# Second attention of a transformer block: expert choice, first projections and packing moved between slots

## What was changed

- Turned rows: both transposes of the next sequence's rows stand in slot 0 (were 0 and 1).
- The query projections 0 and 1 stand in slot 3 (were 4 and 5), behind the first cross scores and ahead of the second and of the softmax transposes of slot 4.
- The choice of experts stands in slot 12 (was 13).
- Slot 18 of every fourth round makes only the first part of the table (`jumps`) and packs one sequence; the next round packs the other three in slot 15 and makes the rest of the table in slot 19. For the last four sequences all is done in the last round.
- GpSimd's waits go by the last front use up to a slot, and by two counts of `packed` per group.

```diff
--- before.py
+++ after.py
@@ -1579,9 +1579,13 @@
              [("g", i) for i in range(DT)])
     NF = len(FRONT)
 
-    FRONT_SLOT = (0, 1, 4, 5, 6, 7, 8, 9, 10, 11, 12, 13, 14, 15, 16, 17, 18, 19)
+    FRONT_SLOT = (0, 0, 3, 3, 6, 7, 8, 9, 10, 11, 12, 13, 14, 15, 16, 17, 18, 19)
     FRONT_AT = {e: [i for i in range(NF) if FRONT_SLOT[i] == e] for e in FRONT_SLOT}
     NSLOT = 4 + NP
+
+    def front_by(e):
+
+        return max(i for i in range(NF) if FRONT_SLOT[i] <= e)
 
 
     ROUTE_AT = {6: ("rT0", "rT1"), 8: ("rL",), 16: ("rX",)}
@@ -1615,7 +1619,7 @@
     NXR = 2
     NG = nseq // BATCH
     C_SLOT = (3, 4, 6, 7)
-    MOMENT_SLOT, RLOG_SLOT, SCALE_SLOT, GROUP_SLOT, CHOOSE_SLOT, PLACE_SLOT, TABLE_SLOT = 15, 1, 2, 10, 13, 17, 18
+    MOMENT_SLOT, RLOG_SLOT, SCALE_SLOT, GROUP_SLOT, CHOOSE_SLOT, PLACE_SLOT, TABLE_SLOT, PACK_SLOT, REST_SLOT = 15, 1, 2, 10, 12, 17, 18, 15, 19
     RES_SLOT = 8
     GATHER_PAIRS, LAST_SLOT = range(4, 12), (9, 12, 15, 18)
     PAIR_OF = (range(0, 2), range(2, TOP_K))
@@ -1796,7 +1800,7 @@
 
                 def scatter(s, b, ks):
                     if b == 0 and ks[0] == 0:
-                        pool.wait_ge(packed, s // BATCH + 1)
+                        pool.wait_ge(packed, 2 * (s // BATCH) + 1 + (s % BATCH > 0))
                         if s in (LAST - 2, LAST - 1):
                             pool.wait_ge(yg_loaded[LAST - 1 - s], 16)
                         else:
@@ -1812,7 +1816,7 @@
                     for e in range(NSLOT):
                         if e in GATHER_PAIRS and 2 <= s + 3 < nseq:
                             i = e - GATHER_PAIRS[0]
-                            pool.wait_ge(f_done, filled(s + 1, FRONT_AT[e][0]))
+                            pool.wait_ge(f_done, filled(s + 1, front_by(e)))
                             gather(s + 3, i // 2, PAIR_OF[i % 2])
                         if e == RES_SLOT and front:
                             at_least(pool, c_step, PICKS * (s + 1))
@@ -2093,7 +2097,7 @@
                     step(nc.vector.tensor_reduce(pickf[:, w].rearrange("p (b k) -> p b k", b=TB), prod[:], AX.X, ALU.add))
                     seen()
                     
-                def table(n):
+                def jumps(n):
                     dve.wait_ge(f_dve, emptied(USE_NO[BATCH * (n + 1) - 1, "rX"]))
                     step(nc.vector.tensor_tensor(nt[:], cnt[:], regs0[:], ALU.subtract))
                     seen()
@@ -2103,9 +2107,12 @@
                     seen()
                     step(nc.vector.tensor_copy(nt[:], cti[:]))
                     seen()
+                    step(nc.vector.tensor_scalar(jump[:], nt[:], float(P), float(REGION), ALU.mult, ALU.subtract))
+                    seen()
+
+                def table(n):
                     step(nc.vector.tensor_tensor(tmp16, tri16[:], nt[:].unsqueeze(1).to_broadcast([P, EXPERTS, EXPERTS]),
                                                  ALU.mult))
-                    step(nc.vector.tensor_scalar(jump[:], nt[:], float(P), float(REGION), ALU.mult, ALU.subtract))
                     seen()
                     step(nc.vector.tensor_reduce(end[:], tmp16, AX.X, ALU.add))
                     seen()
@@ -2117,29 +2124,34 @@
                     nc.vector.tensor_scalar(wofi[:, n], et[:], float(EXPERTS - 1), float(WE), ALU.min, ALU.mult
                                             ).then_inc(table_done, 1)
 
-                def pack(n):
-
-                    w = slice(n * BATCH * PICKS, (n + 1) * BATCH * PICKS)
-                    shape = [P, 2 * PICKS, EXPERTS - 1]
-                    for i in range(2):
-                        half = slice((BATCH * n + 2 * i) * PICKS, (BATCH * n + 2 * i + 2) * PICKS)
-                        step(nc.vector.tensor_tensor(past, pickf[:, half].unsqueeze(2).to_broadcast(shape),
-                                                     regs0[:, 1:].unsqueeze(1).to_broadcast(shape), ALU.is_ge))
-                        seen()
-                        step(nc.vector.tensor_tensor(past, past, jump[:, 0:EXPERTS - 1].unsqueeze(1).to_broadcast(shape), ALU.mult))
-                        seen()
-                        step(nc.vector.tensor_reduce(moved[:, 2 * i * PICKS:2 * (i + 1) * PICKS], past, AX.X, ALU.add))
-                        seen()
-                    step(nc.vector.tensor_tensor(posi, pickf[:, w], moved[:], ALU.add))
-                    seen()
-
-                    step(nc.vector.tensor_scalar(posb, posi, 7, STEP - 1, ALU.arith_shift_right, ALU.bitwise_and))
-                    step(nc.vector.tensor_scalar(posc, posi, P - 1, 2, ALU.bitwise_and, ALU.logical_shift_left))
-                    seen()
-                    step(nc.vector.tensor_scalar(posi, posi, -STEP * P, None, ALU.bitwise_and))
-                    step(nc.vector.tensor_tensor(posc, posc, posb, ALU.add))
-                    seen()
-                    nc.vector.tensor_tensor(picks[:, w], posc, posi, ALU.add).then_inc(packed, 1)
+                def pack(s, count, last=True):
+
+                    m = count * PICKS
+                    w = slice(s * PICKS, s * PICKS + m)
+                    shape = [P, m, EXPERTS - 1]
+                    over, far = past[:, 0:m], moved[:, 0:m]
+                    pi, pb, pc = posi[:, 0:m], posb[:, 0:m], posc[:, 0:m]
+                    step(nc.vector.tensor_tensor(over, pickf[:, w].unsqueeze(2).to_broadcast(shape),
+                                                 regs0[:, 1:].unsqueeze(1).to_broadcast(shape), ALU.is_ge))
+                    seen()
+                    step(nc.vector.tensor_tensor(over, over, jump[:, 0:EXPERTS - 1].unsqueeze(1).to_broadcast(shape), ALU.mult))
+                    seen()
+                    step(nc.vector.tensor_reduce(far, over, AX.X, ALU.add))
+                    seen()
+                    step(nc.vector.tensor_tensor(pi, pickf[:, w], far, ALU.add))
+                    seen()
+
+                    step(nc.vector.tensor_scalar(pb, pi, 7, STEP - 1, ALU.arith_shift_right, ALU.bitwise_and))
+                    step(nc.vector.tensor_scalar(pc, pi, P - 1, 2, ALU.bitwise_and, ALU.logical_shift_left))
+                    seen()
+                    step(nc.vector.tensor_scalar(pi, pi, -STEP * P, None, ALU.bitwise_and))
+                    step(nc.vector.tensor_tensor(pc, pc, pb, ALU.add))
+                    seen()
+                    ins = nc.vector.tensor_tensor(picks[:, w], pc, pi, ALU.add)
+                    if last:
+                        ins.then_inc(packed, 1)
+                    else:
+                        step(ins)
 
                 def statistics(s, par):
                     at_least(dve, c_step, PICKS * s)
@@ -2250,8 +2262,17 @@
                             place(s - 1)
                             weigh(s - 1)
                         if s >= 1 and e == TABLE_SLOT and s % BATCH == 0:
+                            jumps(s // BATCH - 1)
+                            pack(s - BATCH, 1)
+                        if s > BATCH and e == PACK_SLOT and s % BATCH == 1:
+                            pack(s - BATCH, 1, False)
+                            pack(s - BATCH + 1, 2)
+                        if s > BATCH and e == REST_SLOT and s % BATCH == 1:
                             table(s // BATCH - 1)
-                            pack(s // BATCH - 1)
+                        if s == nseq and e == NSLOT - 1:
+                            pack(s - BATCH + 1, 1, False)
+                            pack(s - BATCH + 2, 2)
+                            table(NG - 1)
                         if core and e == MOMENT_SLOT:
                             moments(s)
                         if s >= 1 and e == SCALE_SLOT:
```

## The program it belongs to

```
x = x + attn_a(layernorm(x))
x = x + ffn(layernorm(x))
x = x + attn_b(layernorm(x))    # the change lies here
x = x + ffn(layernorm(x))       # its routing is worked out during attn_b

def attn_b(h):                                 # per sequence, chunks of 128 rows, D = 512
    q, k, v = h @ Wq + bq, h @ Wk + bk, h @ Wv + bv
    gate = sigmoid(h @ Wg + bg)
    attn = softmax(causal(q_chunk @ k_chunk.T * D**-0.5))
    local = attn @ v_chunk
    cross = q_chunk @ state; state += k_chunk.T @ v_chunk
    return ((local + cross) * gate) @ Wo + bo

def route(h):                                  # 16 experts in 4 groups
    scores = sigmoid(h @ Wg.T); s = scores + bias_corr
    # the best 2 groups by the sum of their top 2, then the top 4 experts in them
    # weights: the chosen scores, normalised, times 2.5
```

## Baseline

| what | before |
|---|---|
| time, median of 3 (lowest, highest) | 3330.68 us (3324.78, 3342.89) |
| time of the profiled execution | 3329.18 us |
| span in its trace | 3327.4 us |
| TensorE busy, share of the span | 2854.6 us, 86% |
| VectorE busy | 2212.1 us, 66% |
| ScalarE busy | 1480.5 us, 44% |
| GpSimd busy | 1408.1 us, 42% |
| mean granted TensorE clock | 0.936 |
| TensorE busy in 1850 to 1900 us / in 2200 to 2250 us | 48.43 / 43.35 us |

### Profiler output for the unedited kernel

The page is one execution under the profiler, slowest core; times in us unless marked ns, Lnnn a source line. Parts: engine busy times, 40 slices in busy tenths (PEclk is TensorE's granted clock), DMA queues, the critical chain, the costliest instruction groups (busy, mean ns, idle before and its releaser), DMA issues. The chain is left out here.

```text
span 3327.4 us, 59305 instructions
## 1 busy us (share of the span) xinstructions
PE 2854.6 (86%) x17728; PEld 2175.3 (65%) x17728; DVE 2212.1 (66%) x5557; ACT 1480.5 (44%) x3002; POOL 1408.1 (42%) x1606
## 2 busy tenths in 40 slices
PE   7999899899996769888979999889888938999982
PEld 4556556556564438777867777667666728788861
DVE  8878777877883867863546677657656554476653
ACT  3444455454453225555754343333333316666640
POOL 1332332332332265555125323545554524555555
PEclk9999999999997879999999999999999969999996
DMA  1121121121113246677762222333332238788874
GB/s 67 59 71 53 47 85 46 53 85 46 52 71 108 84 150 232 223 244 265 261 210 87 67 73 68 114 97 95 112 101 75 103 128 278 271 297 304 304 252 127
DMA packets 206294, 454.65 MB, mean 137 GB/s; under 512 B 28304, under 2 KB 119568, under 8 KB 204944
## 3 DMA queue, kind: packets, MB, share of 16 engines
q1 hardware_dynamic: 156816, 316.37, 27.7%
q0 software_dynamic: 49152, 134.28, 12.4%
HBM read 215.15 MB, written 234.88 MB: 135 GB/s over the span
## 5 line engine op out<-in xcount | busy, mean ns | idle before, releaser
L370 POOL TENSOR_SCALAR_AFFINE_SELECT a_pt<-a_pt 128x512 f32<-128x512 f32 (+1 forms) x320 | 178.9, 559 | 666.8 <-ACT a_pt L470 666.2
L470 ACT ACTIVATE a_pt<-a_S 128x384 f32<-128x384 f32 (+3 forms) x640 | 254.7, 452 | 265.4 <-PE a_S L768 262.1
L1035 POOL DMA_INDIRECT slots<-f_xn,k_picks x256 | 258.2, 1009 | 262.5 <-DVE k_picks L1378 112.8
L1793 POOL DMA_INDIRECT k_yg<-made,k_picks x224 | 225.9, 1008 | 337.0 <-DVE k_xin L1953 202.1
L2550 POOL DMA_INDIRECT f_yg<-made,k_picks x256 | 250.3, 978 | 196.9 <-issue 69.4
L618 DVE TENSOR_REDUCE a_mx<-a_FB 128x2 f32<-128x384 f32 (+4 forms) x512 | 275.8, 591 | 27.4 <-PE a_FB L743 16.2
L740 PE MATMUL a_FB<-a_kb,a_qb 128*128 128x192 bf16 (+4 forms) x1024 | 205.1, 266 | 59.5 <-DVE a_mx L618 52.0
L1807 POOL DMA_INDIRECT slots<-b_staged,k_picks x160 | 158.7, 992 | 106.6 <-issue 42.1
L781 PE MATMUL a_PV<-a_pt,a_vv 128*32 128x192 f32 (+4 forms) x2048 | 198.0, 370 | 2.7 <-POOL a_pt L377 2.6
L768 PE MATMUL a_S<-a_qs,a_ks 97*128 97x384 f32 (+3 forms) x640 | 178.4, 361 | 15.5 <-issue 15.2
L740 PEld LDWEIGHTS a_FB<-a_kb,a_qb 128*128 128x128 bf16 x1024 | 101.7, 100 | 136.3 <-DVE a_mx L618 88.2
(11 more groups left out here) (415 smaller groups left out, 7577.3 us busy)
## 6 DMA issues: line engine op xcount, KB each, us to landing
f_xg<-slots SPq DMA_DIRECT2D x160, 512.0 KB
made<-f_ye SPq DMA_DIRECT2D x160, 512.0 KB
slots<-a_zeros SPq DMA_DIRECT2D x16, 2560.0 KB, 9.2
a_xin<-in_x SPq DMA_DIRECT2D x16, 512.0 KB, 10.1
x_after_a<-a_xres SPq DMA_DIRECT2D x16, 512.0 KB, 2.9
f_xin<-x_after_a SPq DMA_DIRECT2D x16, 512.0 KB
f_wexp<-in_w_exp SPq DMA_DIRECT2D x8, 1024.0 KB, 13.1
bases<-f_xin SPq DMA_DIRECT2D x16, 512.0 KB, 4.5
```

Source lines behind the costliest of these rows:

```text
L370: ins = nc.gpsimd.affine_select(out=v[:, :, 0:P], in_=v[:, :, 0:P], compare_op=ALU.is_ge, fill=0.0, base=0, pattern=[[0, nh], [1, P]], cha ...
L470: nc.scalar.activation(pt[:, u % 4, b * w:(b + 1) * w], S[:, s_bank[2 * u + b], 0:w], ACT.Exp).then_inc(e_done, 1)
L1035: nc.gpsimd.indirect_dma_start(out=slots[s // BATCH][:, :], out_offset=bass.IndirectOffsetOnAxis(ap=picks[:, i:i + 1], axis=0), in_=xn[:, ...
L1793: nc.gpsimd.indirect_dma_start(out=yg[:, b, k, :], out_offset=None, in_=made[s // BATCH][:, :], in_offset=bass.IndirectOffsetOnAxis(ap=rou ...
```

## Measured

Slower: a run takes 0.8% more time than it did.

| what | before | with the change |
|---|---|---|
| time, median (lowest, highest) | 3329.99 us (3324.78, 3342.89), 6 runs | 3357.93 us (3352.39, 3360.90), 6 runs |
| ratio to before | | 1.008, 95% interval 1.0062 to 1.0099 |
| span in the trace | 3327.4 us | 3355.8 us |
| mean granted TensorE clock | 0.936 | 0.932 |

The change costs 0.8%. From the chunk scores of the first sequence to those of the last the second attention took 882.4 us before (1775.63 to 2658.02) and takes 906.3 us now (1774.67 to 2681.00): 23.9 of the 28.4 us by which the spans differ.

The account below looks back on a forecast made before the run. TensorE's fixed order was taken to set the pace in the second attention; prefix wait -14, packing -7, bare copies +14, filled transpose waits -8 and last packing +2 gave about -13 us: 3318 us, range 3298 to 3342.

Parts of the forecast that it names:

- the strongest way to end slower: Second attention: standstill keeps its hour, prefix wait gives nothing, later transposes cost 2 us a round at lower clock: 3342 us.
- the waits for transposes that are filled, -8: TensorE's waits at the softmax transposes (17.8 us over the phase), filled by the query projections moved ahead: -8 us.
- The bare copies, +14: TensorE has nothing to run while ScalarE copies the transposes out: about 0.9 us in each of 16 rounds, +14 us.
- The prefix wait, half of 27.5 gone, -14: TensorE's wait for VectorE's choice at the routing's prefix matmuls, 27.5 us: about half goes by choosing a slot sooner.
- what ends that standstill may not come sooner: Doubt for rounds with scatters, where VectorE and ScalarE stand still (11.58 us idle); why only half the prefix wait was counted.
- The packing, -7 once: Packing one sequence instead of four lets VectorE reach the scores sooner, removing that round's 5.83 us wait: about 7 us once.
- The last packing, +2: The longer last packing at the end of the second attention was to cost 2 us.

## Afterwards

### Why the prediction was wrong

The prediction was 3318 us, 13 us under the kernel before, with a range of 3298 to 3342; measured were 3357.93 us against 3329.99, a ratio of 1.008. The sign was wrong. The outcome resembles what it had named as the strongest way to end slower (late transposes at 2 us a round and a prefix wait that gives nothing), but is 16 us above the 3342 us that it gave for it.

In what follows a round is the work of one sequence in the second attention, from its chunk scores to the next. Rounds 1 to 4 are quiet; from round 6 on GpSimd's scatters run into the head of each round. The low parts are what VectorE computes from the turned rows, the rest left by ScalarE's rounding.

**The main cause** is the two query projections put ahead of the softmax transposes. Moved alone, together with the turned rows, they made the kernel 1.3% slower (ratio 1.013, 1.009 to 1.0171). With projections and turned rows put back, the rest of the change is 0.3% faster than before (0.9968, 0.995 to 0.9987), and with only the projections put back it is the same (0.9961, 0.9943 to 0.9979), so the turned rows aren't the cost. In program order TensorE now meets a wait for VectorE's low parts (32.0 us in all) before the second cross scores, which need no such thing and used to run in just that time. And nothing is left to run while ScalarE copies the transposes out: 0.87 us a round, 1.1 us by the length of quiet rounds (52.18 us against 51.05 with the projections put back). That the projections do it is shown by these runs; how the cost divides between the order and the bare copies is read from the waits. With only the second projection put back behind the transposes the ratio was 0.998 (0.9961 to 0.9999), most of the way, and the waits at both places fell (low parts from 32.0 to 15.0 us, copies from 11.1 to 2.4 us). No run put the second cross scores ahead of the projections.

**The term that failed: "the waits for transposes that are filled, -8".** The projections were to fill TensorE's wait for the softmax. That wait (17.8 us to 2640 us of the span, 20.1 to 2690) did go, but it was moved and not filled: TensorE waits 32.0 us at the projection, 12 us more than at the transposes before, because VectorE's low parts are ready only 2.6 us after its mask begins, and now with less work ahead of the wait. I had compared one wait with another by its place, and not asked which independent work stands ahead of each. The sign of this term was wrong. It also had no source: of the 17.8 us, 5.8 were the wait already counted under the packing and 11.5 stood in the rounds with scatters up to 2640 us, where the prediction itself counts no gain. That leaves 0.5 us to fill.

**The bare copies, +14.** With both projections gone from behind the transposes TensorE has nothing to do while ScalarE copies them out, 0.9 us in each of 16 rounds. That was right: the waits there are 11.1 us put down to the copies and 3.5 us put down to "issue", 14.6 in all against 0.9 before, and the four quiet rounds became 1.1 us longer than with the projections put back.

**The prefix wait, half of 27.5 gone, -14.** Choosing the experts a slot sooner was to take TensorE's wait at the prefix matmuls. The wait itself fell to 1.2 us. But of the 27.5 us, 22.7 stood in rounds with scatters, and there that gave next to nothing: with turned rows and projections put back, rounds 6 to 14 took 558.6 us against 559.6 before. VectorE and ScalarE are released only about the end of GpSimd's burst (in round 8 the mask starts 14.37 us after the scores instead of 10.93), and TensorE has 41.1 us of short gaps at the chunk scores in place of 1.4. In the four quiet rounds it gave 1.3 us each, 5.2 us. The half was too much; "what ends that standstill may not come sooner" was the right doubt at the wrong price.

**The packing, -7 once.** Packing one sequence and not four ahead of the scores was to let VectorE reach the mask sooner. With turned rows and projections put back, the round after the first packing (round 5) became 52.1 instead of 64.0 us long: -12, of which about 1.3 are the prefix wait. The same work returned a round later where VectorE was held by the scatters anyway, as said. It isn't free in itself: with the scatters left out as well, that later round took 59.5 us where its neighbours take 51.0.

**The last packing, +2.** From the last round's scores to the first turned tile of the mixture it is 92.7 us with the change (2681.00 to 2773.69) against 90.3 before (2658.02 to 2748.32): 2.4 us.

**What wasn't a term: later projections, round 0 and round 5.** In rounds 5, 7, 8, 10, 11 and 12 of the changed kernel a later projection waits 3.1 to 3.3 us for the bank of a key projection that ScalarE reads late (two of the six are put down to "issue"), 19.5 us in all, where the same wait was 0.5 us at most before. Before one of these readings ScalarE had been idle for 8.54 us, ended by something the profile doesn't name, and it began 1.2 us after the record of a scatter had ended. These waits are gone with the scatters left out, with the projections put back (but for one of 1.9 us in round 14), and with projections and turned rows moved alone (2.5 us in five), so it takes both halves of the change; why is open. Rounds 7, 10, 11 and 14 carry 21.6 of the 25.2 us that the projections cost in rounds 6 to 14, yet rounds 8 and 12 have the wait as well and cost 0.8 and 0.3 us, so the waits can't simply be added up. Round 0 is 55.9 us long, and 49.9 with turned rows and projections put back: it has late VectorE and ScalarE too (mask after 6.7 us), behind a burst of gathers. Round 5 is 57.9 against 52.1 us, with one of those waits of 3.3 us. Together rounds 0 and 5 are 12 us, of which the sum had only the bare copies, some 2 us.

Set against one another by the rounds: the choice and the packing gave -17.6 us (882.4 to 864.8), turned rows and projections cost 41.5 us (864.8 to 906.3): 6.0 in round 0, 4.5 in the quiet rounds, 5.8 in round 5 and 25.2 in rounds 6 to 14. These are single executions; by medians on one chip the gain is 8.9 us.

### What to carry to other kernels

TensorE runs its matmuls in the order of the program, so a wait costs what stands behind it and could have run. Before a piece is moved ahead of a wait, look what it waits for itself, and put it behind all work that needs nothing; and leave one piece in the gap between a product and its copy-out (with only the second projection there, the quiet rounds were at 51.06 us again). A wait taken off an engine counts only up to the next point where all are held by something else: here 22.7 us of waits ahead of such points were worth 1.0 us. And count each wait once: give every term of a sum the row that it takes its microseconds from.

### What the runs showed of the hardware

A burst of scatters on GpSimd's queue holds back what other engines do with TensorE's results. In the changed kernel's rounds 6 to 14 VectorE's mask, which by the program waits for TensorE alone, started 9.8 to 14.9 us after the scores had begun; the scores take 3.73 us. In round 8 VectorE's mask and ScalarE's cast started together (2239.95 and 2240.01 us). Without the scatters the mask came after 3.77 us in all rounds but round 0, behind a burst of gathers, and those in which VectorE was at the packing or the table, and rounds 7 to 9 and 11 to 13 went from 61.6 to 70.6 us down to 52.1 to 53.0 us. In the same stretches TensorE's matmuls show gaps put down to "issue". Which path is blocked isn't settled: no run tried other DMAs, other sizes or a sparser burst. Leaving the scatters out also takes their traffic away, so the runs show that the burst does it, not how.

The Trainium skill, page "SBUF — State Buffer", section "SBUF: two separate sides", says that at the ports of SBUF, the engines' on-chip memory, only VectorE and GpSimd contend, for one shared port pair, and that ScalarE and TensorE wait for nobody. That can't be all of it here, since ScalarE was held for as long as VectorE and TensorE stuttered too.

The Trainium skill, page "Perfetto Trace Analysis", section "Summary: the profiler window per engine type", says that the record of a DMA issued by GpSimd ends with its descriptors, and that the data moves after that. The trace agrees: the last scatter of round 8 has its record from 2236.85 to 2237.82 us, and its packets on GpSimd's queue move from 2238.40 to 2238.91 us. VectorE's mask follows 1.03 us after them. In six of the nine rounds 6 to 14 the mask starts 0.95 to 1.3 us after the last packet of the burst; in rounds 6, 10 and 14 it starts while packets of the burst still move, so the release isn't simply the end of the data.
